# Ranks for every batch alone, half of the last low queries on VectorE, and matmuls into an unread bank ahead of the experts

## The diff under test

Every batch is a rank group of its own. The loop ranks batch b - 2 in round b, and GpSimd scatters batch b - 2 there. VectorE computes the second half of the last batch's low queries. TensorE does 7 matmuls of 512 columns into bank K0, whose content nobody reads any more, behind the last expansion of denominators, 9 behind the last hidden rows, and 28 behind the last ranks. The result that is computed stays the same.

```diff
-GROUPS = ((0, 2), (2, 4), (4, 6), (6, 7), (7, 8))
+GROUPS = tuple((b, b + 1) for b in range(B))
...
-        PAIR_END = {last + 1: g for g, (first, last) in enumerate(GROUPS) if last - first == 2}
+        RANKED_IN = {last + 1: g for g, (first, last) in enumerate(GROUPS) if last + 1 < B}
...
# GpSimd
             def low_queries(b):
-                for h in range(2):
+                for h in range(1 if b == B - 1 else 2):
...
             for b in range(B):
                 low_queries(b)
-                if b >= 3:
-                    scatter_rows(b - 3)
-            for b in range(B - 3, B):
+                if b >= 2:
+                    scatter_rows(b - 2)
+            for b in range(B - 2, B):
                 scatter_rows(b)
...
# VectorE
+            def last_low_queries():
+                v.wait_ge(s_zh, 2 * B)
+                d.tensor_tensor(zl[0:G2, 1, :], zt[:, 1, :], zh[0:G2, 1, :].bitcast(F32), ALU.subtract)\
+                 .then_inc(s_zl, 1)
...
-                if b in PAIR_END:
-                    choose(PAIR_END[b])
+                if b in RANKED_IN:
+                    choose(RANKED_IN[b])
                 if b:
                     tile_statistics(b - 1, (0,))
                 scaled_queries(b)
-                if b in PAIR_END:
-                    read_ranks(PAIR_END[b])
+                if b == B - 1:
+                    last_low_queries()
+                if b in RANKED_IN:
+                    read_ranks(RANKED_IN[b])
...
-                if b in PAIR_END:
-                    finish_rows(PAIR_END[b])
+                if b in RANKED_IN:
+                    finish_rows(RANKED_IN[b])
...
# TensorE, products
-                if b - 1 in PAIR_END:
-                    pe.wait_ge(s_cum, PAIR_END[b - 1] + 1)
+                if b - 1 in RANKED_IN:
+                    pe.wait_ge(s_cum, RANKED_IN[b - 1] + 1)
...
+            def keep_busy(n):
+
+                for _ in range(n):
+                    mm(K0[:, :], wh[0][:, 0:P], wh[0][:, 0:512])
...
                 expand(b)
-                if b in PAIR_END:
-                    ranks(PAIR_END[b])
+                if b in RANKED_IN:
+                    ranks(RANKED_IN[b])
+                if b == B - 1:
+                    pe.wait_ge(s_kt, 2 * B)
+                    pe.wait_ge(s_wh, 3)
+                    keep_busy(7)
...
             hidden(B - 1)
-            ranks(4)
+            keep_busy(9)
+            ranks(B - 1)
+            keep_busy(28)
```

More of the change, by code:

```diff
@@ L1424, in _ @@
                     largest_logits(LASTS[b])
-            choose(3)
-            finish_rows(3)
+            choose(B - 2)
+            finish_rows(B - 2)
             tile_statistics(B - 1, (0,))
-            read_ranks(3)
+            read_ranks(B - 2)
             tile_statistics(B - 1, (1, 2))
-            largest_logits(4)
-            choose(4)
+            largest_logits(B - 1)
+            choose(B - 1)
             statistics(B - 1)
-            read_ranks(4)
-            finish_rows(4)
+            read_ranks(B - 1)
+            finish_rows(B - 1)
             plan()
@@ L1642, in hidden @@
                     if b == B - 1 and t == 2:
-                        ranks(3)
+                        ranks(B - 2)
                     s_ = slice(t * P, (t + 1) * P)
```

## The computation

```python
h = concatenate([tok(x, curve, ...), txt(x_txt, ...)], axis=1)     # 8 x 384 x 192
h = h + attn(layernorm(h), qkv_w, proj_w, proj_b)
h = h + ffn(layernorm(h), router_w, wi, wo)

def attn(x, ...):                 # 12 heads of 16
    q_, k_ = relu(q) + SCALE, relu(k) + SCALE
    kv = einsum("bnhe,bnhd->bhed", k_, v)
    z = 1.0 / (einsum("bnhe,bhe->bnh", q_, k_.sum(1)) + EPS)
    out = einsum("bnhe,bhed->bnhd", q_, kv) * z[..., None]
    return out @ proj_w.T + proj_b

def ffn(x, ...):
    probs = softmax(x @ router_w)
    p, e_idx = max(probs), argmax(probs)
    return p * (relu(x @ wi[e_idx]) @ wo[e_idx])      # the chosen expert alone
```

## The kernel as it stood

| | |
|---|---|
| median of 3 runs | 261.01 us (260.46 to 264.19) |
| profiled execution | 260.43 us, span 258.7 us |
| TensorE busy, granted clock | 74% of the span, 0.931 of full |
| VectorE, ScalarE, GpSimd busy | 71%, 53%, 50% |
| granted clock in 100 to 104, 104 to 110, 110 to 132 us | 1.00, 0.73, 0.50 |
| granted clock in 132 to 160 us | 0.96 |
| TensorE busy in 110 to 116, 116 to 126, 126 to 132 us | 0.57, 0.00, 2.51 us |
| one batch's low queries on GpSimd (two halves) | 1.95 us |
| last plan step on VectorE ends | 117.7 us |
| first transposes of the experts on TensorE | 127.88 us |

### One profiled run, no edit

One profiled execution on the slowest core, in us unless ns is written; L12 is line 12 of the kernel. 1 busy time (PEld: TensorE's weight loads), 2 busy tenths in 40 slices (PEclk: granted clock), 3 DMA queues, 4 the chain that ended last, 5 costly groups with the idle time before them and its releaser, 6 DMA issues.

```text
span 258.7 us, 5547 instructions
## 1 busy us (share of the span) xinstructions
PE 192.7 (74%) x1378; PEld 178.6 (69%) x1378; DVE 184.3 (71%) x578; ACT 136.2 (53%) x354; POOL 130.4 (50%) x205
## 2 busy tenths in 40 slices
PE   0229125799999999500188999999999999999940
PEld 0224014589999897500188999999999999999930
DVE  7898986457787887777138987789766666767740
ACT  2012663137767555360157986678665565567620
POOL 8787984033326667778704557355433331223730
PEclk9999999979999999755569999999999999999995
DMA  3207900000001107222289625662111011273000
GB/s 82 52 11 193 275 5 1 0 3 0 0 3 48 51 32 218 96 82 72 77 246 233 192 78 153 203 198 63 63 63 58 35 48 48 66 232 103 32 21 2
DMA packets 19731, 22.23 MB, mean 86 GB/s; under 512 B 3027, under 2 KB 16681, under 8 KB 19712
## 3 DMA queue, kind: packets, MB, share of 16 engines
q1 hardware_dynamic: 16800, 16.79, 24.1%
q0 software_dynamic: 2912, 5.23, 5.9%
HBM read 15.28 MB, written 7.13 MB: 87 GB/s over the span
## 4 chain that ended last, share of the span: by engine, by line
PE 58%; DVE 20%; issue 6%; ACT 5%; POOL 3%; DMA 2%; ACTq 1%; SPq 1%; POOLq 0%; DVEq 0%
PE bank L1534 53%; DMA raw<-wo_dram 2%; PE bank L1631 2%; POOL whl L760 2%; ACT whl L949 2%; DVE hl L1469 2%; PE bank L1706 2%; PE bank L1577 1%; DVE whl L1464 1%; DVE tmp L1016 1%; DVE vq L1016 1%; ACTq L431 1%; POOL rows L718 1%; ACT gp L833 1%; DVE vs L1149 1%
## 5 line engine op out<-in xcount | busy, mean ns | idle before, releaser
L1534 PE MATMUL bank<-xh,whl 128*128 128x256 f32 x360 | 58.2, 288 | 1.6 <-DVE xh L1458 1.6
L1534 PE MATMUL bank<-whl,hh 128*128 128x384 f32 x180 | 55.2, 371 | 2.2 <-DVE hl L1469 2.2
L1534 PEld LDWEIGHTS bank<-xh,whl 128*128 128x128 f32 x360 | 51.9, 196 | 2.0 <-DVE xh L1458 2.0
L753 POOL DMA_INDIRECT out_dram<-sa,sr x30 | 29.4, 981 | 47.4 <-DVE sa L1513 40.7
L1469 DVE SCALAR_TENSOR_TENSOR hl<-bank,hh 128x512 fp32r<-128x512 f32 x45 | 31.1, 691 | 21.0 <-ACT hh L954 20.4
L954 ACT ACTIVATE hh<-bank 128x512 fp32r<-128x512 f32 x45 | 26.6, 591 | 36.4 <-PE bank L1534 36.4
L1534 PE MATMUL bank<-whl,hl 128*128 128x192 f32 x180 | 45.1, 250 | 0.0
L1534 PEld LDWEIGHTS bank<-whl,hh 128*128 128x128 f32 x180 | 33.8, 188 | 4.4 <-DVE hl L1469 3.6
L760 POOL TENSOR_TENSOR whl<-raw,whl 128x1152 fp32r<-128x1152 f32 x8 | 21.2, 2658 | 27.3 <-ACT whl L980 27.3
L1534 PEld LDWEIGHTS bank<-whl,hl 128*128 128x128 f32 x180 | 34.4, 191 | 0.0
L1513 DVE SCALAR_TENSOR_TENSOR sa<-bank,prob,sa 128x192 f32<-128x192 f32 x60 | 24.5, 417 | 8.7 <-PE bank L1534 4.9
(11 more groups left out here) (306 smaller groups left out, 444.5 us busy)
## 6 DMA issues: line engine op xcount, KB each, us to landing
raw<-wo_dram SPq DMA_DIRECT2D x8, 576.0 KB, 7.9
hs<-rows SPq DMA_DIRECT2D x16, 204.0 KB, 2.6
raw<-wi_dram SPq DMA_DIRECT2D x8, 384.0 KB, 3.6
raw<-wi_dram SPq DMA_DIRECT2D x16, 192.0 KB, 4.4
rows<-fill SPq DMA_DIRECT2D x8, 204.0 KB, 6.8
out_dram<-sa,sr POOLq DMA_INDIRECT x30, 2.3
wq_in<-qkv_wT_dram SPq DMA_DIRECT2D x1, 432.0 KB, 4.1
rows<-row,slots POOLq DMA_INDIRECT x24, 2.7
```

The lines of the kernel that those rows point to most:

```text
L753: g.indirect_dma_start(out=out_rows, out_offset=bass.IndirectOffsetOnAxis(ap=sr[r][:, s_:s_ + 1].bitcast(U32), axis=0), in_=yr[r][:, s_, : ...
L1534: return t_.matmul(o, l, r_, start=start, stop=stop)
```

## A guess before measuring

The prediction took GpSimd, the last engine to finish ahead of the experts, as the bound. Its terms, +4.1 - 3.8 - 0.5 us, came to about 0: 260.8 us likeliest, 257.3 to 263.6 us 8 times in 10.

## Timing with the edit

Change in run time: +1.8%.

The kernel became slower: 264.95 us median (263.19 to 267.57) against 260.74 us for the kernel before on the same chip, ratio 1.018, 95% interval 1.0114 to 1.0246.

What follows compares the result with a forecast made beforehand.

Steps and rivals of the forecast that it cites:

- the sum stopped at GpSimd: Ahead of the experts: GpSimd finishes last, with scatters until 122.24 us, then two weight-tile splits (5.20 us) and the weight load.
- Longer loop: Attention loop, bound by VectorE: about +0.7 us per batch, some +3.6 us in five, +0.5 us in the batch before.
- Three scatters fewer: GpSimd behind the loop: nine scatters left instead of twelve, at 1.33 or 1.28 us apiece, about -3.8 us.
- Half a low query on VectorE: Last batch: about 1 us leaves GpSimd, but VectorE does it ahead of batch 5's rank reads; counted as nothing.
- Matmuls into the unread bank: TensorE, last hidden rows and behind the ranks: clock kept up in those rows, likely falling again before the experts; -0.5 us.
- The way to slower that was named: Attention loop: rank matmuls and their reads hold up TensorE's next products, 1 us in each of six batches, giving 267 us.

## Review

### Why the prediction was wrong

**The main cause.** The kernel became 4.2 us slower (264.95 against 260.74 us) because VectorE's four opening weight splits now run at the same time as GpSimd's two and stand still under them: 9.07 us instead of 3.57. The first block's rows were there at 128.43 us, only 1.63 later than before, and VectorE took them up at 132.44, 4.0 us late. With GpSimd's two splits taken out of the changed kernel, the ratio to the kernel before fell from 1.018 to 0.9987 (0.9929 to 1.0045), while the same edit in the kernel before gave 0.9949. With VectorE's splits held back in the kernel before, so that they met GpSimd's, that kernel became slower by 0.93% (0.37 to 1.5%), its loop and ranks unchanged. The Trainium skill, page "SBUF — State Buffer", section "Who interferes with whom", says that a VectorE instruction with two SBUF inputs contends with a GpSimd instruction that reads SBUF, and calls the lock on the ports that they share exclusive; these traces agree, with one split at 6465 ns beside 946 ns for its like, and GpSimd's at 2.65 us, close to their 2.63 before.

**The step that failed: the sum stopped at GpSimd.** The prediction took the scatters' end for what the experts wait for, and counted only the loop against the scatters; VectorE's own work ahead of the first rows was no term of it. Before, VectorE split from 117.8 to 121.4 us and GpSimd from 122.24, nine tenths of a microsecond apart. The change delayed the plan by 5.6 us (117.7 to 123.3 us), because the loop and the last ranks are on its path, and the scatters by 1.63, because those had been shortened. So the two splits met, and 4.0 us of waiting for VectorE came on top of the 1.63. The rows to see it stood in the trace before: where VectorE's splits end and where GpSimd's begin.

**Longer loop, forecast +4.1 us: right in size, in part by luck.** It measured +4.43 us. Four batches went from 7.15 to 7.80 us by rank work, 0.65 each, near the forecast of about 0.7 (half of 2.1 less 0.58 is 0.76, which it rounded down). But the batch before them grew by 0.09 us and not by 0.5. The last grew by 1.77 us, since the hidden rows of batch 6 ran at a granted clock of 0.57 in that stretch, near the lower of the two levels. In two other runs of kernels with the same loop those rows ran at full clock, and it took 45.29 instead of 46.92 us: there the rank work alone made +2.80. Why the clock fell in the one and not in the others the traces don't show.

**Three scatters fewer, forecast -3.8 us: mis-sized.** From the last scaled queries to the last scatter's end, the time fell from 19.30 to 16.47 us, by 2.83. Two scatters no longer ran beside VectorE's splits (1.45 and 1.43 us before, 0.97 after), which gave 0.95 us more. But the first late scatter came 4.21 us behind the last scaled queries instead of 3.30, and the last batch's waited 1.35 us for its ranks instead of 0.30. Sum: -3.84 - 0.95 + 0.91 + 1.05 = -2.83.

**Half a low query on VectorE, counted as nothing: it delayed the scatters by about 0.9 us.** It took 1.02 us and began 0.59 us after VectorE was free, and the rank read that frees the scatters comes behind it. GpSimd did the other half from 108.59 to 109.61 us, so the 1.02 us can hold a standstill too; no run separates them. With the rank groups back in pairs and the rest of the change kept, the first late scatter was still 4.28 us behind the last scaled queries, and the kernel at 1.010 of the time before (1.0042 to 1.0157).

**Matmuls into the unread bank, counted as -0.5 us: nothing gained.** They did keep the clock up in part of the last hidden rows. That these rows don't release the last scatter, as the prediction had it, was wrong in the changed kernel: the last ranks come behind them and behind nine of the matmuls, and the last batch's scatters and the plan wait for these ranks. The nine took 3.23 us, and without any of the added matmuls the path from the last scaled queries to the first expert was 0.7 us shorter (25.04 against 25.74 us). The 28 ended at 124.8 us and the clock was down again by the first expert block, as forecast: in the five microseconds from its first transposes the granted clock was 0.50 with the matmuls, without them, and in the kernel before.

**The way to slower that was named** (rank matmuls holding up the next batch's products on TensorE, 1 us in each of six batches, 267 us) didn't happen: in the four batches at 7.80 us VectorE never waited for TensorE ahead of the scaled queries. It did once, 1.74 us in the last batch, at the low clock.

### What to carry to other kernels

When a change moves two engines by different amounts, look for what they do that so far ran one after the other: elementwise work on VectorE and on GpSimd that had been 0.9 us apart made the rows wait 4 us when it met. A sum over the path of one engine is finished only when the next consumer's own queue is checked: here VectorE had work ahead of the rows it was thought to wait for. And taking the meeting away by moving work can hit another victim: with VectorE's splits moved ahead of GpSimd's, the plan of blocks met them instead, and an instruction on 18 elements took 5.82 us instead of 0.17.

### What was not expected of the hardware

- VectorE lost although it came first in the records. In the changed kernel its split began at 123.45 us, GpSimd's at 123.87; with VectorE's splits moved ahead of GpSimd's, an instruction that needs 0.17 us began at 121.27, GpSimd's split at 121.85, and it ended at 127.09 with the splits. It got nothing in between GpSimd's two instructions either, as the excess of 5.52 us is about the length of both (5.22). The Trainium skill, page "SBUF — State Buffer", section "Who interferes with whom", has the order of issue decide who blocks; by the starts in the records it would have been GpSimd's turn to wait, and it didn't. The profile's times for GpSimd are rough, so the records may not give the true order; no run here settles that.
- It goes the other way with scatters. GpSimd's indirect DMAs took 1.45 and 1.43 us instead of 0.97 beside VectorE's splits (117.81 to 121.38 us in the kernel before), but the one that began just ahead of them did not:

```profile
117.76 0.97 POOL L718 DMA_INDIRECT rows<-row,slots  x1 [0.30 <-DVEq L1397]
119.04 1.45 POOL L718 DMA_INDIRECT rows<-row,slots  x1 [0.30 <-issue]
120.79 1.43 POOL L718 DMA_INDIRECT rows<-row,slots  x1 [0.30 <-issue]
```

The Trainium skill, page "SBUF — State Buffer", section "Who interferes with whom", reports that a VectorE copy stalled such a DMA and a `tensor_tensor` did not; here the measurement differs: these splits are `tensor_tensor`, and the two scatters beside them took nearly 0.5 us longer. The traces don't show the reason.
- A semaphore that GpSimd's sequencer raised behind the last scatter in program order no longer held VectorE back at 119.67 us, 4.8 us before GpSimd was through (124.49 us). Raised by a memset of the engine, it held until the scatters were done: VectorE began at 120.30 us, behind the memset at 120.14.
